# A quantised feed-forward stage: rounding and limits redistributed between two engines, and the maximum over partitions taken another way

## The chip, the core and the metric

The kernel runs as one program on one core of a Trainium2 chip. A core has five engines with their own instruction queues: TensorE (PE, matrix products and transposes), VectorE (DVE), ScalarE (ACT), GpSimd (POOL) and SyncE (SP, which issues most DMAs). They are ordered by semaphores alone. The metric is device time in microseconds of a whole execution, median of several runs; lower is better.

## The reference

A small language-model tower: 16 sequences of 256 tokens with 256 features, so 4096 rows. After an embedding with causal attention and an MLP, and a rotary attention, comes the stage that is changed, a feed-forward layer with simulated 8-bit quantisation. It is followed by a recurrent layer and a ternary MLP. The changed stage, with `x` the layer-normalised rows:

```python
def _act_fake_quant(x, clip_factor):
    scale = jax.nn.sigmoid(clip_factor) * jnp.max(jnp.abs(x)) / QMAX
    return jnp.clip(_ste_round(x / scale), -QMAX - 1.0, QMAX) * scale
...
xq = _act_fake_quant(x, clip_x[0])
gate = jnp.einsum('bsh,ih->bsi', xq, _weight_fake_quant(w_gate))
up = jnp.einsum('bsh,ih->bsi', xq, _weight_fake_quant(w_up))
h = _act_fake_quant(jax.nn.silu(gate) * up, clip_down[0])
return jnp.einsum('bsi,hi->bsh', h, _weight_fake_quant(w_down))
```

The maximum is one number over the whole tensor, so nothing can be rounded before all rows have been seen: once before the gate and up products (704 hidden channels), and once more between them and the down product.

## The kernel before

The rows stay in SBUF in `H`, 128 partitions by 32 tiles of 256 features. The stage works on 8 groups (`GROUPS`) of 4 tiles, 512 rows each, and on 6 blocks (`IB`) of 128 hidden channels. It has two parts with a barrier between them.

The first part starts with the maximum. The rotary stage has left each row's mean, reciprocal deviation, highest and lowest value, so VectorE forms the maximum of each partition in five small instructions (`top`, line 1760), GpSimd takes the maximum over the 128 partitions (`partition_all_reduce`, line 1700), and VectorE derives the scale `sx`, its reciprocal `ix`, and the per-row and per-channel factors `rinv` and `gsc` (lines 1762 to 1765). Then for each group:

- VectorE quantises the group (`quantise`, lines 1726 to 1737): per tile it subtracts the mean and multiplies by `rinv`, then over all four tiles at once it applies both limits, adds the number MAGIC (1.5 times 2^23, which rounds an f32 to an integer) and subtracts it again into bf16.
- TensorE transposes the group (`turn`, line 1678), ScalarE copies the result to SBUF (`turned`, line 1707).
- For each of 6 blocks TensorE forms gate and up (line 1690), ScalarE takes Silu of gate (line 1714), VectorE multiplies up by it into `hid` (line 1743) and takes the largest absolute value of the block (line 1746). The buffers of gate, up and Silu hold two blocks, so TensorE and ScalarE can be two blocks ahead of VectorE at most.

The order on each engine is written out: VectorE quantises group g+1 after block 0 of group g, TensorE transposes it before block 3, ScalarE copies it after block 3. `groups` runs group 0 and group 7 as straight code and the six between in a hardware loop, two groups to a turn.

The second part takes the maximum of `hmax` over the partitions in the same way, and then for each group: VectorE scales and limits `hid` in two instructions of 128x3072 (`clip`, lines 1796 and 1798), ScalarE takes MAGIC off into bf16 (line 1816), TensorE forms the down product in 24 matrix products (line 1826), VectorE multiplies it by the scales into `scaled` (line 1808), and GpSimd adds that to `H` (line 1781). VectorE's order is clip of group g+2, then `scaled` of group g. There is one buffer `scaled`, so a group's multiplication waits for GpSimd's addition of the group before.

Of the kernel before, what the change touches and what calls it, by code (L numbers as in the profile page):

```python
# [15 lines left out]
P = 128  # L16
# [624 lines left out]
GT = 4  # L641
# [981 lines left out]
def quantised_mlp(nc, sem, H, k):  # L1623

    W = GT * P
    with ExitStack() as ctx:
# [4 lines left out]
        mean, rs, hi, lo = (k[n] for n in ("mean", "rs", "hi", "lo"))  # L1631
        magic = sb("magic", [P, 1], F32)
        drow2 = sb("drow2", [P, D], F32)
        top = sb("top", [P, 1], F32)
        topall = sb("topall", [P, 1], F32)
# [3 lines left out]
        rinv = sb("rinv", [P, TILES], F32)  # L1639

        d_chain, top_ready, all_ready = (s_(n) for n in ("d_chain", "top_ready", "all_ready"))
        xi_ready, xt_done, xt_ready, g_done, u_done = (s_(n) for n in ("xi_ready", "xt_done", "xt_ready", "g_done", "u_done"))
        sil_ready, hid_ready, x_chain = (s_(n) for n in ("sil_ready", "hid_ready", "x_chain"))
        ready, x_maxed = s_("ready"), s_("x_maxed")

        xq = sb("xq", [P, GT, D], F32)
        xr = sb("xr", [P, GT, D], F32)
# [5 lines left out]
        hq = sb("hq", [P, 2, IB, W], BF16)  # L1653
# [3 lines left out]
        with ExitStack() as inner:  # L1657
# [3 lines left out]
            psU = pw("psU", [P, 2, W], F32)  # L1661
            def groups(eng, group):

                group(0, 0, False)
                with eng.Fori(0, (GROUPS - 2) // 2) as pair:
                    group(pair * 2 + 1, 1, False)
                    group(pair * 2 + 2, 0, False)
                group(GROUPS - 1, (GROUPS - 1) % 2, True)

            with nc.Block() as block:  # L1670
                @block.tensor
                def _(pe):
# [51 lines left out]
                def _(dve):  # L1724
                    def quantise(g):
                        for t in range(GT):
                            i = dve.tensor_scalar(xq[:, t, :], H[:, bass.ds(g * GT + t, 1), :],
                                                  mean[:, bass.ds(g * GT + t, 1)], rinv[:, bass.ds(g * GT + t, 1)],
                                                  ALU.subtract, ALU.mult)
                        i.then_inc(x_chain, 1)  # L1730
                        dve.wait_ge(x_chain, 3 * g + 1)
                        dve.tensor_scalar(xr[:, :, :], xq[:, :, :], QMAX, -QMAX - 1, ALU.min, ALU.max).then_inc(x_chain, 1)
                        dve.wait_ge(x_chain, 3 * g + 2)
                        dve.tensor_scalar(xr[:, :, :], xr[:, :, :], MAGIC, None, ALU.add).then_inc(x_chain, 1)
                        dve.wait_ge(x_chain, 3 * g + 3)
# [25 lines left out]
                    dve.wait_ge(all_ready, 1)  # L1761
# [749 lines left out]
```

## Time and profile before

| what | value |
|---|---|
| median of three runs | 2117.29 us (2116.39 to 2119.46) |
| the profiled execution's own time | 2119.0 us |
| its span, first to last instruction | 2117.2 us |
| mean granted TensorE clock | 0.932 |
| busy share of PE, DVE, ACT, POOL | 85%, 67%, 57%, 23% |
| first part of the stage: from the partition maxima to the last block maximum | 1515.9 to 1627.7 us |
| second part: to GpSimd's last addition | 1628.0 to 1687.0 us |

The shares are averages over six stages. The changed stage is some 172 us of the span, and there the picture differs from the page's: from 1515 to 1628 us VectorE is busy 94.4 of 113 us, TensorE 66.6 and ScalarE 41.4; from 1628 to 1688 us VectorE 50.0 of 60 us, TensorE 31.1, GpSimd 26.7 and ScalarE 22.8. Granted clock 1.00 is TensorE's level of 2.4 GHz, 0.50 that of 1.2 GHz; a value between them is a stretch that saw both. Lengths of matrix products contain a modelled tail.

### The profile page before, as it was taken

The numbers are of one execution on the slowest core, as the hardware profiler recorded it, in microseconds if no ns is written. First come the engines' busy times: TensorE is split into PE (matmuls) and PEld (weight loads), VectorE is DVE, ScalarE is ACT, GpSimd is POOL, SyncE is SP. The second block draws the span as 40 slices with busy tenths as digits, with TensorE's granted clock in tenths as the row PEclk, the third lists the DMA queues.
The fourth block names the chain that finished last, engine by engine and source line by source line (L and its number), as shares of the span: only waits on it lengthen the run. The fifth ranks groups of instructions, "written<-read, shape, count | busy, mean of one in ns | idle before, by whom it ended". The sixth has DMA issues, their size and how long they took to land. (4 is left out here: it accounts for less than half of the span.)

```text
span 2117.2 us, 37949 instructions
## 1 busy us (share of the span) xinstructions
PE 1802.2 (85%) x11500; PEld 1326.4 (63%) x11500; DVE 1425.3 (67%) x4807; ACT 1198.3 (57%) x3247; POOL 477.1 (23%) x685
## 2 busy tenths in 40 slices
PE   6999999999999999599997999999565577765555
PEld 5788888888888887366665677677322366643333
DVE  5566666666666665252226888888599778878884
ACT  3455555555555555123226989988534343338887
POOL 6222222222222220200003333344000511112221
PEclk9999999999999999799999999999877789976776
DMA  8100000000000000500000000000000000000000
GB/s 200 18 1 1 0 0 0 1 0 1 0 1 0 0 0 1 210 1 1 0 1 1 1 0 0 0 0 0 1 0 0 0 1 0 0 1 13 22 20 25
DMA packets 17196, 27.74 MB, mean 13 GB/s; under 512 B 3024, under 2 KB 13904, under 8 KB 16720
## 3 DMA queue, kind: packets, MB, share of 16 engines
q1 hardware_dynamic: 15568, 22.53, 3.0%
q0 software_dynamic: 1536, 4.20, 1.5%
q8 instruction: 32, 0.52, 0.1%
q14 instruction: 60, 0.49, 0.1%
HBM read 22.52 MB, written 4.19 MB: 13 GB/s over the span
## 5 line engine op out<-in xcount | busy, mean ns | idle before, releaser
L505 ACT ACTIVATE t_pr<-t_sm,t_nmx 128x256 f32<-128x256 f32 x512 | 253.2, 496 | 89.4 <-DVE t_nmx L366 89.4
L366 DVE CUSTOM_DVE_ANT_0 t_sm<-t_ring,t_mask 128x256 f32<-128x256 f32 x512 | 181.5, 420 | 150.0 <-issue 99.7
L258 PE MATMUL t_ring<-t_xT,t_wqk 128*128 128x256 f32 x1024 | 233.6, 382 | 0.7 <-ACT t_xT L522 0.7
L258 PEld LDWEIGHTS t_ring<-t_xT,t_wqk 128*128 128x128 f32 x1024 | 191.2, 192 | 24.5 <-ACT t_xT L522 1.1
L514 ACT ACTIVATE t_at<-t_ring,t_bv 128x256 f32<-128x256 f32 x128 | 53.6, 470 | 255.1 <-PE t_ring L303 255.1
L383 DVE TENSOR_SCALAR t_pr<-t_pr,t_rsu 128x256 f32<-128x256 f32 x512 | 147.0, 351 | 4.6
L899 ACT ACTIVATE m_hid<-m_psH,m_bias 128x512 f32<-128x512 f32 x64 | 44.0, 687 | 176.6 <-PE m_psH L821 176.6
L1579 ACT ACTIVATE r_pr<-r_sm,r_nmx 128x256 f32<-128x256 f32 x256 | 130.4, 509 | 14.3 <-DVE r_nmx L1453 14.3
L821 PE MATMUL m_psH<-m_xT,m_w 128*128 128x512 f32 x256 | 123.7, 607 | 8.3 <-ACT m_xT L891 8.3
L528 ACT ACTIVATE t_pT<-t_ring 128x512 f32<-128x512 f32 x256 | 129.1, 581 | 0.0
L278 PE MATMUL t_ring<-t_qk 64*128 64x256 f32 x1024 | 128.2, 390 | 0.8 <-DVE t_qk L375 0.8
L268 PE MATMUL t_ring<-t_wv,t_xT 128*128 128x256 f32 x512 | 127.8, 393 | 0.0
L303 PE MATMUL t_ring<-t_pT,t_vs 128*64 128x256 f32 x1024 | 124.7, 385 | 2.4 <-ACT t_vs L533 2.4
L1451 DVE CUSTOM_DVE_ANT_0 r_sm<-r_psS,kr_mask 128x256 f32<-128x256 f32 x256 | 106.7, 417 | 24.0 <-PE r_psS L1299 20.7
L291 PE MATMUL t_ring<-t_ident,t_pr 128*128 128x128 f32 x1024 | 122.4, 273 | 0.0
L313 PE MATMUL t_psO<-t_wo,t_at 128*128 128x256 f32 x512 | 121.1, 380 | 0.9 <-ACT t_at L514 0.9
L831 PE MATMUL m_psO<-m_w,m_hid 128*128 128x256 f32 x512 | 121.3, 380 | 0.0
L291 PEld LDWEIGHTS t_ring<-t_ident,t_pr 128*128 128x128 f32 x1024 | 115.9, 141 | 6.9 <-issue 0.6
L831 PEld LDWEIGHTS m_psO<-m_w,m_hid 128*128 128x128 f32 x512 | 96.3, 190 | 37.6 <-issue 23.4
L278 PEld LDWEIGHTS t_ring<-t_qk 64*128 64x128 f32 x1024 | 93.7, 187 | 34.1 <-issue 24.2
L951 DVE TENSOR_TENSOR m_out<-m_psO,m_bias 128x256 f32<-128x256 f32 x32 | 11.3, 417 | 148.2 <-PE m_psO L831 148.2
L268 PEld LDWEIGHTS t_ring<-t_wv,t_xT 128*128 128x128 f32 x512 | 93.1, 192 | 26.5 <-issue 16.2
(276 smaller groups left out, 4137.6 us busy)
## 6 DMA issues: line engine op xcount, KB each, us to landing
out_dram<-b_res SPq DMA_DIRECT2D x16, 256.0 KB, 2.1
m_w<-in_mlp_W_dram SPq DMA_DIRECT2D x2, 1024.0 KB, 6.2
m_braw<-in_ter_w_dram SPq DMA_DIRECT2D x2, 1024.0 KB, 13.8
t_tokb<-in_tok_x_dram SPq DMA_DIRECT2D x1, 1920.0 KB
t_wqk<-in_tok_Wq_dram SPq DMA_DIRECT2D x4, 256.0 KB, 4.1
t_wqk<-in_tok_Wk_dram SPq DMA_DIRECT2D x4, 256.0 KB, 4.8
t_wv<-in_tok_Wv_dram SPq DMA_DIRECT2D x4, 256.0 KB, 5.2
t_wo<-in_tok_Wo_dram SPq DMA_DIRECT2D x1, 1024.0 KB
```

What stands on the lines that cost most here:

```text
L258: m = pe.matmul(out[:, j * T:(j + 1) * T], wqk[:, u, j, k, i * P:(i + 1) * P], xT[:, k, :], start=(k == 0), stop=(k == KB - 1))
L268: m = pe.matmul(out[:, t * 2 * P:(t + 1) * 2 * P], xT[:, k, t * P:(t + 1) * P], wv[:, u, k, :], start=(k == 0), stop=(k == KB - 1))
L278: m = pe.matmul(outs[h][0][:, t * T:(t + 1) * T], qk[h * DH:(h + 1) * DH, i, 0, t * P:(t + 1) * P], qk[h * DH:(h + 1) * DH, i, 1, :], star ...
L291: m = pe.transpose(out[:, k * T + t * P:k * T + (t + 1) * P], pr[:, par, i, h * NT + t, k * P:(k + 1) * P], ident[:, :])
L303: m = pe.matmul(out[h * DH:(h + 1) * DH, i * T:(i + 1) * T], vs[:, u % 2, k, c:c + DH], pT[:, i, h, k, :], start=(k == 0), stop=(k == NT - ...
L366: m = dve.tensor_tensor_reduce(sm[:, i, j, :], ps_in[:, t * T:(t + 1) * T], mask[:, par, t, :], -1.0, UNSET, ALU.add, ALU.min, nmx[:, i, j ...
L383: m = dve.tensor_scalar(pr[:, par, i, j, :], pr[:, par, i, j, :], rsu[:, i, j:j + 1], None, ALU.mult)
L505: m = nc.scalar.activation(pr[:, par, i, j, :], sm[:, i, j, :], ACT.Exp, bias=nmx[:, i, j:j + 1], scale=-1.0, accum_out=su[:, i, j:j + 1])
L528: nc.scalar.activation(pT[:, i, h, :, :].rearrange("p k t -> p (k t)"), ps_in[:, :], ACT.Copy).then_inc(done, 1)
L821: m = pe.matmul(psH[:, j % 2, :], w1[:, kb, j * P:(j + 1) * P], xT[:, kb, :], start=(kb == 0), stop=(kb == KB - 1))
L831: m = pe.matmul(psO[:, t, :], hid[:, j % 2, t * P:(t + 1) * P], w2[:, j, :], start=(j == 0 and t % 2 == 0), stop=(j == FB - 1), skip_group ...
L1579: nc.scalar.activation(pr[:, par, h, 0:T], sm[:, par, h, 0:T], ACT.Exp, bias=nmx[:, par, h, 1:2], scale=-1.0, accum_out=su[:, 1, blk, h, f ...
```

## The change

The centring moves from VectorE to ScalarE: one activation per tile computes `H` times `rinv` plus `nmr`, where `nmr` is minus the mean times `rinv` (one new small VectorE instruction). VectorE rounds with one instruction (MAGIC added and taken off, result in bf16) and limits the bf16 integers with a second. ScalarE is given the rows of group g+2 after its Silu of block 4 of group g, and those of groups 0 and 1 before everything else. The block maxima are taken over two blocks at a time, after every second block. The loop in `groups` becomes straight code on all engines. The maximum over partitions no longer goes to GpSimd: TensorE transposes `top` to one row, VectorE reduces that row to `peak`, and TensorE multiplies a row of ones by `peak`, which puts it on every partition. In the second part ScalarE scales `hid` and adds MAGIC in place, and VectorE then applies the upper limit and takes MAGIC off into bf16, and applies the lower limit in bf16 in place. `hq` has three buffers instead of two.

```diff
-                group(0, 0, False)
-                with eng.Fori(0, (GROUPS - 2) // 2) as pair:
-                    group(pair * 2 + 1, 1, False)
-                    group(pair * 2 + 2, 0, False)
-                group(GROUPS - 1, (GROUPS - 1) % 2, True)
+                for g in range(GROUPS):
+                    group(g, g % 2, g == GROUPS - 1)
...
+                    pe.wait_ge(top_ready, 1)
+                    pe.transpose(psP[0:1, 0:P], top[:, :], ident[:, :]).then_inc(top_turned, 1)
+                    pe.wait_ge(peak_ready, 1)
+                    pe.matmul(psP[:, P:P + 1], ones[0:1, :], peak[0:1, :], start=True, stop=True).then_inc(top_spread, 1)
                     turn(0)
                     groups(pe, gate_up)
-
-                @block.gpsimd
-                def _(pool):
-                    pool.wait_ge(top_ready, 1)
-                    pool.partition_all_reduce(topall[:, :], top[:, :], P, bass.bass_isa.ReduceOp.max).then_inc(all_ready, 1)
...
+                    def scaled_rows(g):
+                        need(act, x_chain, g)
+                        for t in range(GT):
+                            c = g * GT + t
+                            i = nc.scalar.activation(xq[:, t, :], H[:, c, :], ACT.Identity, bias=nmr[:, c:c + 1],
+                                                     scale=rinv[:, c:c + 1])
+                        i.then_inc(xq_ready, 1)
...
                             if m == 3 and not last:
                                 turned(g + 1, 1 - slot)
-
+                            if m == 4 and g + 2 < GROUPS:
+                                scaled_rows(g + 2)
+
+                    act.wait_ge(ready, 1)
+                    scaled_rows(0)
+                    scaled_rows(1)
                     turned(0, 0)
-                    act.wait_ge(ready, 1)
                     groups(act, group)
...
                     def quantise(g):
-                        for t in range(GT):
-                            i = dve.tensor_scalar(xq[:, t, :], H[:, bass.ds(g * GT + t, 1), :],
-                                                  mean[:, bass.ds(g * GT + t, 1)], rinv[:, bass.ds(g * GT + t, 1)],
-                                                  ALU.subtract, ALU.mult)
-                        i.then_inc(x_chain, 1)
-                        dve.wait_ge(x_chain, 3 * g + 1)
-                        dve.tensor_scalar(xr[:, :, :], xq[:, :, :], QMAX, -QMAX - 1, ALU.min, ALU.max).then_inc(x_chain, 1)
-                        dve.wait_ge(x_chain, 3 * g + 2)
-                        dve.tensor_scalar(xr[:, :, :], xr[:, :, :], MAGIC, None, ALU.add).then_inc(x_chain, 1)
-                        dve.wait_ge(x_chain, 3 * g + 3)
+
+                        dve.wait_ge(xq_ready, g + 1)
+                        dve.tensor_scalar(xr[:, :, :], xq[:, :, :], MAGIC, -MAGIC, ALU.add, ALU.add).then_inc(x_chain, 1)
+                        dve.wait_ge(x_chain, g + 1)
                         need(dve, xt_done, g)
-                        dve.tensor_scalar(xi[:, :, :], xr[:, :, :], -MAGIC, None, ALU.add).then_inc(xi_ready, 1)
+                        dve.tensor_scalar(xi[:, :, :], xr[:, :, :], QMAX, -QMAX - 1, ALU.min, ALU.max).then_inc(xi_ready, 1)
...
-                        dve.wait_ge(hid_ready, n + 1)
-                        dve.tensor_reduce(hmax[:, m, bass.ds(g, 1)], hid[:, m, bass.ts(g, W)], AX.X, ALU.max,
-                                          apply_absolute_value=True).then_inc(x_maxed, 1)
+                        if m % 2 == 1:
+                            dve.wait_ge(hid_ready, n + 1)
+                            dve.tensor_reduce(hmax[:, m - 1:m + 1, g], hid[:, m - 1:m + 1, g * W:(g + 1) * W], AX.X, ALU.max,
+                                              apply_absolute_value=True).then_inc(x_maxed, 1)
...
-                    dve.wait_ge(all_ready, 1)
-                    c.link(dve.tensor_scalar(sx[:, :], topall[:, :], sig[:, 0:1], 1.0 / QMAX, ALU.mult, ALU.mult))
+                    dve.memset(ones[0:1, :], 1.0)
+                    dve.wait_ge(top_turned, 1)
+                    dve.tensor_reduce(peak[0:1, :], psP[0:1, 0:P], AX.X, ALU.max).then_inc(peak_ready, 1)
+                    dve.wait_ge(top_spread, 1)
+                    c.link(dve.tensor_scalar(sx[:, :], psP[:, P:P + 1], sig[:, 0:1], 1.0 / QMAX, ALU.mult, ALU.mult))
...
+                    dve.scalar_tensor_tensor(nmr[:, :], mean[:, :], -1.0, rinv[:, :], ALU.mult, ALU.mult)
...
                     def clip(g):
-                        h = hid[:, :, g * W:(g + 1) * W]
-                        dve.tensor_scalar(h, h, ix[:, :], QMAX, ALU.mult, ALU.min).then_inc(clipped, 1)
-                        dve.wait_ge(clipped, 2 * g + 1)
-                        dve.tensor_scalar(h, h, -QMAX - 1, MAGIC, ALU.max, ALU.add).then_inc(clipped, 1)
+
+                        dve.wait_ge(rounded, g + 1)
+                        need(dve, y_done, g - 2)
+                        q = hq[:, g % 3, :, :]
+                        dve.tensor_scalar(q, hid[:, :, g * W:(g + 1) * W], MAGIC + QMAX, -MAGIC, ALU.min, ALU.add
+                                          ).then_inc(clipped, 1)
+                        dve.wait_ge(clipped, g + 1)
+                        dve.tensor_scalar(q, q, -QMAX - 1, None, ALU.max).then_inc(hq_ready, 1)
...
+                    act.wait_ge(ready2, 1)
                     for g in range(GROUPS):
-                        act.wait_ge(clipped, 2 * g + 2)
-                        need(act, y_done, g - 1)
-                        nc.scalar.activation(hq[:, g % 2, :, :], hid[:, :, g * W:(g + 1) * W], ACT.Identity,
-                                             bias=magic[:, :]).then_inc(hq_ready, 1)
+                        h = hid[:, :, g * W:(g + 1) * W]
+                        nc.scalar.activation(h, h, ACT.Identity, bias=magic[:, :], scale=ix[:, :]).then_inc(rounded, 1)
```

The second part's maximum is changed like the first, with its own semaphores and `ready2` raised by the reciprocal `ix`.

ScalarE at the start of the first part and in group 0 (`q_xT` is the copied transposed group, `q_sil` Silu of gate, `q_xq` the centred rows). Before:

```order
L1707 ACTIVATE q_xT<-q_psX 128x1024
L1714 ACT_TABLE_LOAD
L1714 ACTIVATE q_sil<-q_psG,q_gsc 128x512 x4
L1707 ACTIVATE q_xT<-q_psX 128x1024
L1714 ACTIVATE q_sil<-q_psG,q_gsc 128x512 x2
```

After:

```order
L1714 ACTIVATE q_xq<-H,q_nmr,q_rinv 128x256 x8
L1708 ACTIVATE q_xT<-q_psX 128x1024
L1723 ACT_TABLE_LOAD
L1723 ACTIVATE q_sil<-q_psG,q_gsc 128x512 x4
L1708 ACTIVATE q_xT<-q_psX 128x1024
L1723 ACTIVATE q_sil<-q_psG,q_gsc 128x512
L1714 ACTIVATE q_xq<-H,q_nmr,q_rinv 128x256 x4
L1723 ACTIVATE q_sil<-q_psG,q_gsc 128x512 x5
```

Eight centring activations now stand ahead of the first copy, and four of them stand between the Silu of block 4 and that of block 5. There is one table load as before.

VectorE in group 0, from the first block to the last of the group (`q_hid` is the hidden block, `q_hmax` its maxima, `q_xr` and `q_xi` the rounded rows). Before:

```order
L1743 SCALAR_TENSOR_TENSOR q_hid<-q_psU,q_gsc,q_sil 128x512
L1746 TENSOR_REDUCE q_hmax<-q_hid 128x1
L1727 TENSOR_SCALAR q_xq<-H,k_mean,q_rinv 128x256 x4
L1732 TENSOR_SCALAR q_xr<-q_xq 128x1024
L1734 TENSOR_SCALAR q_xr<-q_xr 128x1024
L1737 TENSOR_SCALAR q_xi<-q_xr 128x1024
L1743 SCALAR_TENSOR_TENSOR q_hid<-q_psU,q_gsc,q_sil 128x512
L1746 TENSOR_REDUCE q_hmax<-q_hid 128x1
```

After:

```order
L1750 SCALAR_TENSOR_TENSOR q_hid<-q_psU,q_gsc,q_sil 128x512
L1741 TENSOR_SCALAR q_xr<-q_xq 128x1024
L1744 TENSOR_SCALAR q_xi<-q_xr 128x1024
L1750 SCALAR_TENSOR_TENSOR q_hid<-q_psU,q_gsc,q_sil 128x512
L1754 TENSOR_REDUCE q_hmax<-q_hid 128x2
L1750 SCALAR_TENSOR_TENSOR q_hid<-q_psU,q_gsc,q_sil 128x512 x2
L1754 TENSOR_REDUCE q_hmax<-q_hid 128x2
```

Two instructions stand where seven stood, and one maximum of two blocks follows two multiplications.

VectorE in the second part, from the clip of group 2 on (`q_scaled` is the scaled down product, `q_hq` the integers for TensorE). Before:

```order
L1796 TENSOR_SCALAR q_hid<-q_hid,q_ix 128x6x512
L1798 TENSOR_SCALAR q_hid<-q_hid 128x6x512
L1808 TENSOR_TENSOR q_scaled<-q_psD,q_drow 128x256 x4
L1796 TENSOR_SCALAR q_hid<-q_hid,q_ix 128x6x512
L1798 TENSOR_SCALAR q_hid<-q_hid 128x6x512
```

After:

```order
L1813 TENSOR_SCALAR q_hq<-q_hid 128x3072
L1816 TENSOR_SCALAR q_hq<-q_hq 128x3072
L1826 TENSOR_TENSOR q_scaled<-q_psD,q_drow 128x256 x4
L1813 TENSOR_SCALAR q_hq<-q_hid 128x3072
L1816 TENSOR_SCALAR q_hq<-q_hq 128x3072
```

The order is the same; the two clip instructions now write the bf16 tensor, and the second also reads it.

## Rows read from the trace of the kernel before

**Rows 1.** Timeline, first maximum: start, length (us), engine, line, operation [idle before, releaser].

```profile
1521.00 0.38 POOL L1700 PARTITION_ALL_REDUCE q_topall<-q_top  x1 [6.84 <-issue]
...
1521.41 0.21 DVE L1762 TENSOR_SCALAR q_sx<-q_topall,k_sig 128x1 f32<-128x1 f32 x1 [5.34 <-POOL q_topall L1700]
...
1522.14 0.23 DVE L1765 TENSOR_SCALAR q_gsc<-k_wsc,q_sx 128x12 f32<-128x12 f32 x1
...
1526.97 1.02 ACT L1707 ACTIVATE q_xT<-q_psX 128x1024 bf16<-128x1024 bf16 x1 [19.93 <-PE q_psX L1678]
...
1529.17 1.28 ACT L1714 ACT_TABLE_LOAD   x1 [1.18 <-PE q_psG L1690]
...
1531.26 0.75 DVE L1743 SCALAR_TENSOR_TENSOR q_hid<-q_psU,q_gsc,q_sil 128x512 f32<-128x512 f32 x1 [5.42 <-ACT q_sil L1714]
```

**Rows 2.** Timeline, four f32 transposes in a row in the next stage.

```profile
1691.14 1.12 PE L1909 MATMUL l_psX<-k_ident,l_xn 128*128 128x128 f32 x4 [8.68 <-DVE l_xn L2018]
```

**Rows 3.** Timeline, gate and up product: straight code, the loop, the end.

```profile
1542.21 0.74 DVE L1743 SCALAR_TENSOR_TENSOR q_hid<-q_psU,q_gsc,q_sil 128x512 f32<-128x512 f32 x1
...
1542.98 0.69 DVE L1746 TENSOR_REDUCE q_hmax<-q_hid 128x1 f32<-128x512 f32 x1
...
1543.59 0.74 DVE L1743 SCALAR_TENSOR_TENSOR q_hid<-q_psU,q_gsc,q_sil 128x512 f32 x1
...
1543.65 0.69 ACT L1714 ACTIVATE q_sil<-q_psG,q_gsc 128x512 f32<-128x512 f32 x1 [0.55 <-PE q_psG L1690]
...
1548.68 1.04 PE L1678 MATMUL q_psX<-k_identb,q_xi 128*128 128x128 bf16 x8 [3.26 <-DVE q_xi L1737]
...
1556.11 0.74 DVE L1743 SCALAR_TENSOR_TENSOR q_hid<-q_psU,q_gsc,q_sil 128x512 f32 x1
...
1626.96 0.69 DVE L1746 TENSOR_REDUCE q_hmax<-q_hid 128x1 f32<-128x512 f32 x1
```

**Rows 4.** Groups of VectorE instructions by form: busy, mean ns, idle before.

```profile
L1746 DVE TENSOR_REDUCE q_hmax<-q_hid 128x1 f32<-128x512 f32 x12 | 8.2, 686 | 0.4
...
L1737 DVE TENSOR_SCALAR q_xi<-q_xr 128x1024 bf16<-128x1024 f32 x8 | 5.6, 694 | 0.3
...
L995 DVE TENSOR_REDUCE m_lim<-m_raw 128x2 f32<-128x1536 f32 x1 | 1.7, 1743 | 0.0
```

**Rows 5.** Timeline, ScalarE with scale and bias per partition, two later stages.

```profile
1721.16 0.99 ACT L1995 ACTIVATE l_oT<-l_psB,k_lvec 128x256 f32<-128x256 f32 x2
...
1936.10 2.37 ACT L2273 ACTIVATE b_hf<-b_h,b_magic,b_fac 128x1024 f32<-128x1024 f32 x2 [0.21 <-DVE b_fac L2310]
```

**Rows 6.** Windows, TensorE: stretch, length, busy (instructions), granted clock, DMA, GB/s.

```profile
1548.00:1549.00 1.00, 0.32 (x4) 0.50 0.00 0
...
1617.20:1625.40 8.20, 6.21 (x24) 1.00 0.00 0
...
1757.00:1758.00 1.00, 0.00 (x0) 1.00 0.00 0
```

**Rows 7.** Timeline, second maximum and down product.

```profile
1628.74 0.21 DVE L1790 TENSOR_SCALAR q_sx<-q_topall,k_sig 128x1 f32<-128x1 f32 x1 [0.56 <-POOL q_topall L1778]
...
1633.22 2.85 ACT L1816 ACTIVATE q_hq<-q_hid,q_magic 128x3072 bf16<-128x3072 f32 x1 [7.67 <-DVE q_hid L1798]
...
1634.95 1.76 DVE L1798 TENSOR_SCALAR q_hid<-q_hid 128x3072 f32<-128x3072 f32 x1
...
1640.91 1.42 DVE L1808 TENSOR_TENSOR q_scaled<-q_psD,q_drow 128x256 f32<-128x256 f32 x4 [0.68 <-PE q_psD L1826]
...
1647.80 1.40 DVE L1808 TENSOR_TENSOR q_scaled<-q_psD,q_drow 128x256 f32<-128x256 f32 x4
...
1649.13 1.81 DVE L1796 TENSOR_SCALAR q_hid<-q_hid,q_ix 128x3072 f32<-128x3072 f32 x1
...
1649.29 3.85 POOL L1781 TENSOR_TENSOR H<-H,q_scaled 128x1024 f32<-128x1024 f32 x1 [3.02 <-DVE q_scaled L1808]
...
1650.97 3.79 DVE L1798 TENSOR_SCALAR q_hid<-q_hid 128x3072 f32<-128x3072 f32 x1
```

More of the change, by code:

```diff
@@ L1631, in quantised_mlp @@
         mean, rs, hi, lo = (k[n] for n in ("mean", "rs", "hi", "lo"))
+        ident = k["ident"]
         magic = sb("magic", [P, 1], F32)
+        ones = sb("ones", [P, P], F32)
+        peak = sb("peak", [P, 1], F32)
         drow2 = sb("drow2", [P, D], F32)
         top = sb("top", [P, 1], F32)
-        topall = sb("topall", [P, 1], F32)
         sx = sb("sx", [P, 1], F32)
@@ L1639, in quantised_mlp @@
         rinv = sb("rinv", [P, TILES], F32)
-        d_chain, top_ready, all_ready = (s_(n) for n in ("d_chain", "top_ready", "all_ready"))
+        nmr = sb("nmr", [P, TILES], F32)
+        d_chain, top_ready, top_turned, peak_ready, top_spread = (s_(n) for n in ("d_chain", "top_ready", "top_turned", "peak_ready", "top_spread"))
         xi_ready, xt_done, xt_ready, g_done, u_done = (s_(n) for n in ("xi_ready", "xt_done", "xt_ready", "g_done", "u_done"))
         sil_ready, hid_ready, x_chain = (s_(n) for n in ("sil_ready", "hid_ready", "x_chain"))
-        ready, x_maxed = s_("ready"), s_("x_maxed")
+        ready, x_maxed, xq_ready = s_("ready"), s_("x_maxed"), s_("xq_ready")
         xq = sb("xq", [P, GT, D], F32)
-        xr = sb("xr", [P, GT, D], F32)
+        xr = sb("xr", [P, GT, D], BF16)
         xi = sb("xi", [P, GT, D], BF16)
@@ L1652, in quantised_mlp @@
         hmax = sb("hmax", [P, IB, GROUPS], F32)
-        hq = sb("hq", [P, 2, IB, W], BF16)
+        hq = sb("hq", [P, 3, IB, W], BF16)
         scaled = sb("scaled", [P, GT, D], F32)
@@ L1771, in quantised_mlp @@
             psD = inner.enter_context(nc.psum_tensor("q_psD", [P, 2, GT, D], F32))
+            psP = inner.enter_context(nc.psum_tensor("q_psP2", [P, 512], F32))
             hq_ready, y_done, y_read, sc_done, r_done = (s_(n) for n in ("hq_ready", "y_done", "y_read", "sc_done", "r_done"))
-            clipped, chain2, top2, all2 = (s_(n) for n in ("clipped", "chain2", "top2", "all2"))
+            rounded, clipped, chain2 = (s_(n) for n in ("rounded", "clipped", "chain2"))
+            top2, turned2, peak2, spread2, ready2 = (s_(n) for n in ("top2", "turned2", "peak2", "spread2", "ready2"))
             with nc.Block() as block:
@@ L1812, in _ @@
                 def _(act):
+                    act.wait_ge(ready2, 1)
                     for g in range(GROUPS):
-                        act.wait_ge(clipped, 2 * g + 2)
-                        need(act, y_done, g - 1)
-                        nc.scalar.activation(hq[:, g % 2, :, :], hid[:, :, g * W:(g + 1) * W], ACT.Identity,
-                                             bias=magic[:, :]).then_inc(hq_ready, 1)
+                        h = hid[:, :, g * W:(g + 1) * W]
+                        nc.scalar.activation(h, h, ACT.Identity, bias=magic[:, :], scale=ix[:, :]).then_inc(rounded, 1)
                 @block.tensor
                 def _(pe):
+                    pe.wait_ge(top2, 1)
+                    pe.transpose(psP[0:1, 0:P], top[:, :], ident[:, :]).then_inc(turned2, 1)
+                    pe.wait_ge(peak2, 1)
+                    pe.matmul(psP[:, P:P + 1], ones[0:1, :], peak[0:1, :], start=True, stop=True).then_inc(spread2, 1)
                     for g in range(GROUPS):
@@ L1825, in _ @@
                             for m in range(IB):
-                                i = pe.matmul(psD[:, g % 2, t, :], hq[:, g % 2, m, t * P:(t + 1) * P], dT[:, m, :],
+                                i = pe.matmul(psD[:, g % 2, t, :], hq[:, g % 3, m, t * P:(t + 1) * P], dT[:, m, :],
                                               start=(m == 0), stop=(m == IB - 1))
```

13 lines of the change are left out of this document (7 added, 6 removed).

## The prediction

> **What bounds the kernel now.** I read the page first, then the timeline of the changed stage, then the groups by form for prices, the windows of TensorE for its clock, and the timeline of two later stages for operations that the stage lacks. Only the changed stage can move, so everything is argued from it.
>
> At the head VectorE stands idle 5.34 us until GpSimd's maximum comes, and GpSimd's own idle time before it is put down to nothing but its issue [rows 1]. In the gate and up product VectorE is the bound: the multiplication of block 0 starts at 1543.59 in group 1 and at 1556.11 in group 2, 12.52 us for a group, nearly without a gap, while TensorE waits up to 3.26 us for the quantised rows and comes back at 1.2 GHz [rows 3, 6]. A block costs VectorE 0.77 + 0.61 = 1.38 us in straight code (multiplication to its maximum, maximum to the next multiplication) [rows 3].
>
> In the second part the period between two `scaled` is 6.89 us, again VectorE's, but it holds a piece of GpSimd. The second clip takes 1.76 us when GpSimd is idle and 3.79 us when it follows GpSimd's addition, and that addition, which starts 0.16 us after the first clip, is itself held up to 3.85 us [rows 7]. They run in turn, and about 2.03 us of GpSimd's work lies on VectorE's path. **A rule beside it:** the Trainium skill, page "SBUF — State Buffer", section "Who interferes with whom", says that VectorE in a two-port mode and GpSimd take a shared pair of ports for a whole instruction and the other blocks fully; the trace agrees, and by that rule this piece stays however short the second clip becomes, so the sum by it is the one below.
>
> **The change part by part.**
>
> *Head, first maximum.* GpSimd's 5.34 us wait goes [rows 1]. In its place VectorE waits for a one-column transpose, reduces 128 numbers, and waits for a product of one column. No row shows these alone: four f32 transposes took 1.12 us [rows 2], so one hop is between 0.28 and 1.12; I take 0.45 for each hop with its semaphores and 0.3 for the reduction, 1.2 to 1.3 in all (ends 0.9 to 2.5). Gain 4.0 us.
>
> From `sx` to the first multiplication the trace has 1531.26 - 1521.41 = 9.85 us. Now: `sx` to the end of `gsc` 0.96, as before; `nmr` adds 0.24; four centring activations, rounding 0.69 [rows 4], then four more activations (the buffer `xq` is single, so they wait for the rounding), since ScalarE's first copy stands behind them, then the copy 1.02, the table load 1.28, Silu 0.69. The price of a centring activation: the pair with scale and bias at 256 columns took 0.99 us from PSUM, 0.44 for the further one; the pair of 1024 columns from SBUF took 2.37 [rows 5], 1.185 each, less 768 columns at 0.93 ns (2.85 us over 3072 [rows 7]) gives 0.47. I take 0.50 to the next and 2.1 us for four. So 0.96 + 0.24 + 2.1 + 0.69 + 2.0 + 1.02 + 1.28 + 0.69 and four hops of 0.05 is 9.2. The table load no longer waits 1.18 us for gate [rows 1], since the wait for `ready` has gone from there, which is what pays for the second four activations. Gain 0.7. Head: 4.7.
>
> *A group of the gate and up product, VectorE.* Six multiplications stay. Two in a row cost 0.66 to the next, as a maximum does (0.69 long, 0.61 to the next [rows 3]); the second is followed by its maximum after 0.77. A maximum of 1024 lies half way between 686 and 1743 ns [rows 4], 1.22, 1.14 to the next. Three pairs are 3 x (0.66 + 0.77 + 1.14) = 7.7 us. Rounding in one instruction, f32 in, bf16 out, is the form of row L1737, 0.69, 0.73 to the next that depends on it. The limits read and write bf16, and no instruction of the trace does. Its ends are the part of such an instruction that doesn't grow with the columns (0.694 us at 1024 and 1.76 at 3072 [rows 4, 7] leave 0.16) and the same form in f32, 0.69; data of half the width, so I take the middle, 0.43, or 0.35 to the next. Sum 8.8. The Trainium skill, page "VectorE: DVE Perf Modes", section "The perf-mode tier table (the rule you actually need)", gives 693 ns for 2048 bf16 columns against 1227 in f32; by that the estimate for 1024 columns is 0.43 and the sum is the same.
>
> *The same group, ScalarE.* Four activations now stand between Silu of block 4 and of block 5. From the end of the multiplication of block 2 (T) it takes 0.70 until Silu of block 4 starts (1542.95 to 1543.65 [rows 3]), because gate may only then be written; Silu goes on at T + 1.3, the rows until T + 3.3, Silu of block 5 until T + 4.0, and the multiplication of block 5 starts at T + 4.05. VectorE alone would be there at T - 0.08 + 0.77 + 1.14 + 0.66 = T + 2.5. So a new wait of 1.55 us comes into each of groups 0 to 5, behind which VectorE's maximum and the next group's blocks queue, and TensorE for its free buffers. A group takes 10.35; group 6, without rows to centre, 8.8; group 7, without rounding, 7.7. Sum 6 x 10.35 + 8.8 + 7.7 = 78.6, against 1627.65 - 1531.26 = 96.4 before [rows 1, 3]. This contains the loop's own cost, as straight code's pitch was used throughout.
>
> *TensorE.* It needs its clock. At 2.4 GHz 24 products had 6.21 us of busy time in a stretch of 8.20 us [rows 6], so it fits into 10.35 with about 4 us of idle in pieces of at most 1.35 us. The clock fell behind a gap of 3.26 us [rows 3, 6] and stayed full over an idle microsecond [rows 6]. It will start the part at 1.2 GHz and may dip now and then: I allow 1.5 us (ends 0 and 14, the rival below). Gain of the product: 96.4 - 78.6 - 1.5 = 16.3.
>
> *Second part.* The maximum over partitions goes from 0.56 us [rows 7] to 1.3: lost 0.75. From `sx` to the first `scaled` it was 1640.91 - 1628.74 = 12.17. Now two small instructions (0.46), three ScalarE activations of 2.85, the first 2.95 with its scale pointer, the clip of group 2 with 1.76 + 0.96, and two hops: 11.9. Gain 0.25. The first clip is now the form without a pointer, 1.76 instead of 1.81; the second, bf16, lies between 0.16 and 1.76, middle 0.96. The period becomes 6.89 - 0.05 - 0.80 = 6.04; there are five with a clip in them. Gain 4.25. The last two, without a clip, are GpSimd's chain and stay. ScalarE runs ahead with 2.85 per group, hidden under 6.04. Second part: 3.75.
>
> **Sum.** 4.7 + 16.3 + 3.75 = 24.75. The profiled execution took 2119.0 us with a span of 2117.2, so it would take 2094.25; it lies 1.7 above the median of the three runs, and against that median (2117.29) the change gives 2092.5.
>
> **The rivals.**
>
> *bf16 without a gain.* The bf16 limits take as long as in f32: 0.27 more in seven groups and 0.8 in five periods, some 6 us: 2098.5. For it: no row shows the operation. Against: half the bytes.
>
> *The clock stays down.* If TensorE keeps falling to 1.2 GHz in most groups, its 6.21 us per group become at most 12.4, against 10.35: 7 x 2 = 14 us: 2106.5. For it: the clock did fall once per group before; against: the long gap that preceded it, the wait for quantised rows, is gone.
>
> *GpSimd's piece goes too.* If the short bf16 clip slips in ahead of GpSimd's addition, up to 2.03 us of each of five periods goes as well: 2082.5. For it: GpSimd and VectorE start within 0.16 us of each other. Against: before, GpSimd was next in turn each time, as the second clip waits for the first.
>
> *It doesn't do what it says.* bf16 instructions run at one column a cycle, as the maximum does (1.22 at 1024, and by the same slope 3.33 at 3072): 0.79 in eight groups and 2.37 in eight clips, 25 us: 2117.5, no change.
>
> *Slower: straight code has to be fetched.* Six groups per engine were three turns of one loop, and are now six copies. If each new copy made an engine wait as GpSimd's issue did (6.84 us [rows 1]), six would cost 41 us: 2133. It decides from 24.75 / 6 = 4.1 us per copy. Against: groups 0 and 7 are straight code already and group 0 ran without such a wait [rows 3].
>
> **How the numbers follow.** Forecast 58%, its own range 2088 to 2098; bf16 without a gain 14%; clock 10%; GpSimd's piece gone 9%; no change 4%; slower 5%. The 8 in 10 range must hold the forecast and most of the bf16 and clock cases and reach towards the low one: 2085 to 2106. What a measurement of this kernel can tell from no change is about 0.2%, 4.2 us; all cases but the last two are faster by more than that: faster 0.91, same 0.04, slower 0.05.
>
> **What would show it.** In the profile after: `sx` about 1.3 us behind the partition maxima; first multiplication 9.2 us after `sx`; group pitch 10.3 to 10.5 us with a wait of about 1.5 us of VectorE on Silu before block 5, and none on the rounded rows; bf16 limits 0.43 and 0.96 us; granted clock near 1.00 between the groups; `scaled` every 6.0 us with the second clip stretched by about 2 us behind GpSimd. A pitch of 12 us or a clock near 0.5 would make the forecast wrong, as would a wait of VectorE on centring.

## The result, and the profile after

The changed kernel takes 2091.4 us (median of four runs, 2089.42 to 2092.01) against 2117.33 for the kernel before (2116.39 to 2119.46): the ratio is 0.9875, 95% interval 0.9857 to 0.9892. The forecast of 2092.5 us was 1.1 us off.

The profiled execution took 2089.42 us (span 2087.6), 29.6 less than that of before, but not all of that belongs to the change: `top` starts at 1513.50 instead of 1515.89, behind code that is the same in both. Over all the traces of this study that start lies between 1513.4 and 1515.9, and what follows the stage takes between 428.7 (addition on VectorE) and 431.9 us (straight code alone) in code that no version changes. So the parts are measured inside the stage, from the start of `top` to the next stage's first GpSimd instruction: 171.97 us before, 145.13 after.

| part of the stage, us | before | after | gain | forecast |
|---|---|---|---|---|
| end of `top` to `sx` | 5.33 | 1.41 | 3.92 | 4.0 |
| `sx` to the first multiplication | 9.85 | 9.03 | 0.82 | 0.7 |
| gate and up product, to the end of its last maximum | 96.39 | 78.09 | 18.30 | 16.3 |
| second maximum, end of `top` to `sx` | 0.57 | 1.39 | -0.82 | -0.75 |
| `sx` to the first `scaled` | 12.17 | 11.78 | 0.39 | 0.25 |
| five periods of `scaled` | 34.39 | 30.10 | 4.29 | 4.25 |
| rest of the stage | 13.27 | 13.33 | -0.06 | 0 |
| whole | 171.97 | 145.13 | 26.84 | 24.75 |

The head, from the timeline of the kernel after (start, length, engine, line, operation, tiles; in brackets the idle time before and what ended it), answers to [rows 1]:

```profile
1513.50 0.19 DVE L1768 TENSOR_REDUCE q_top<-k_hi 128x1 f32<-128x32 f32 x1
1513.74 0.37 PE L1697 MATMUL q_psP<-k_ident,q_top 128*1 128x128 f32 x1 [6.24 <-DVE q_top L1768]
1514.15 0.28 DVE L1771 TENSOR_REDUCE q_peak<-q_psP 1x1 f32<-1x128 f32 x1 [0.34 <-PE q_psP L1697]
1514.48 0.58 PE L1699 MATMUL q_psP<-q_peak,q_ones 1*128 1x1 f32 x2 [0.37 <-DVE q_peak L1771]
1515.10 0.22 DVE L1773 TENSOR_SCALAR q_sx<-q_psP,k_sig 128x1 f32<-128x1 f32 x1 [0.67 <-PE q_psP L1699]
...
1516.20 2.07 ACT L1714 ACTIVATE q_xq<-H,q_nmr,q_rinv 128x256 f32<-128x256 f32 x4 [11.55 <-DVE q_gsc L1777]
...
1519.04 2.08 ACT L1714 ACTIVATE q_xq<-H,q_nmr,q_rinv 128x256 f32<-128x256 f32 x4 [0.76 <-DVE q_xr L1741]
...
1522.03 1.28 ACT L1723 ACT_TABLE_LOAD   x1
...
1524.13 0.75 DVE L1750 SCALAR_TENSOR_TENSOR q_hid<-q_psU,q_gsc,q_sil 128x512 f32<-128x512 f32 x1 [4.67 <-ACT q_sil L1723]
```

The two hops took 0.37 and 0.58 us with 0.28 between them, and the table load stands directly behind ScalarE's copy without a wait.

A group of the gate and up product, same view (answers to [rows 3]); it starts with the multiplication at 1534.39 and the next with that at 1544.65:

```profile
1534.39 0.74 DVE L1750 SCALAR_TENSOR_TENSOR q_hid<-q_psU,q_gsc,q_sil 128x512 f32<-128x512 f32 x1
1535.05 0.68 DVE L1741 TENSOR_SCALAR q_xr<-q_xq 128x1024 bf16<-128x1024 f32 x1
...
1535.77 0.43 DVE L1744 TENSOR_SCALAR q_xi<-q_xr 128x1024 bf16<-128x1024 bf16 x1
...
1540.05 2.06 ACT L1714 ACTIVATE q_xq<-H,q_nmr,q_rinv 128x256 f32<-128x256 f32 x4
...
1540.60 0.74 DVE L1750 SCALAR_TENSOR_TENSOR q_hid<-q_psU,q_gsc,q_sil 128x512 f32<-128x512 f32 x1
...
1542.02 1.24 ACT L1723 ACTIVATE q_sil<-q_psG,q_gsc 128x512 f32<-128x512 f32 x2
1542.72 0.75 DVE L1750 SCALAR_TENSOR_TENSOR q_hid<-q_psU,q_gsc,q_sil 128x512 f32<-128x512 f32 x1 [1.39 <-ACT q_sil L1723]
1543.51 1.22 DVE L1754 TENSOR_REDUCE q_hmax<-q_hid 128x2 f32<-128x1024 f32 x1
...
1544.65 0.74 DVE L1750 SCALAR_TENSOR_TENSOR q_hid<-q_psU,q_gsc,q_sil 128x512 f32<-128x512 f32 x1
```

VectorE has one gap, 1.39 us, and it ends with a Silu that stood behind four centring activations. Groups 0 to 5 take 10.25 to 10.26 us, group 6 takes 8.77. TensorE's clock in the product, from the windows (stretch, its length, busy time of PE, granted clock, DMA share, GB/s), first after:

```profile
1524.10:1602.30 78.20, 51.07 (x244) 1.00 0.00 1
```

and the same stretch of before:

```profile
1531.30:1627.60 96.30, 62.35 (x241) 0.82 0.00 0
```

The second part, from the timeline of after (answers to [rows 7]):

```profile
1615.91 1.41 DVE L1826 TENSOR_TENSOR q_scaled<-q_psD,q_drow 128x256 f32<-128x256 f32 x4
1617.24 1.75 DVE L1813 TENSOR_SCALAR q_hq<-q_hid 128x3072 bf16<-128x3072 f32 x1
1617.40 3.80 POOL L1793 TENSOR_TENSOR H<-H,q_scaled 128x1024 f32<-128x1024 f32 x1 [105.63 <-DVE q_scaled L1826]
1619.02 3.00 DVE L1816 TENSOR_SCALAR q_hq<-q_hq 128x3072 bf16<-128x3072 bf16 x1
1621.95 1.40 DVE L1826 TENSOR_TENSOR q_scaled<-q_psD,q_drow 128x256 f32<-128x256 f32 x4
```

The period is 6.04 us here and 6.02 in the mean of five. The bf16 clip is as long as 3.00 us behind GpSimd's addition; where GpSimd is idle, at 1609.43, it takes 0.96.

### The profile page after: what moved, and what is told of

It is laid out like the page before. It is cut to its first block and busy times, and to the rows that moved or that the text cites. A ratio compares the mean times of both kernels' runs of the same rounds, so it can differ in the third digit from the quotient of the medians.

```text
span 2087.6 us, 37656 instructions
## 1 busy us (share of the span) xinstructions
PE 1790.4 (86%) x11506; PEld 1319.8 (63%) x11506; DVE 1396.1 (67%) x4747; ACT 1212.9 (58%) x3279; POOL 477.2 (23%) x683
```

## The experiments

The runs' times are medians, each with its ratio to the kernel before on the same chip; the stage and its parts are read from each run's trace. The kernel before took 2118.3 to 2118.6 us beside these runs and 2117.33 beside the changed kernel, so a difference between a run's time and the changed kernel's 2091.4 us can hold some 1 us that belongs to the rounds; the stage, read inside a trace, does not.

**The first maximum.** Only the maximum over partitions goes back to GpSimd, in both places:

```diff
-                    pe.transpose(psP[0:1, 0:P], top[:, :], ident[:, :]).then_inc(top_turned, 1)
...
-                    pe.matmul(psP[:, P:P + 1], ones[0:1, :], peak[0:1, :], start=True, stop=True).then_inc(top_spread, 1)
...
+                    pool.partition_all_reduce(topall[:, :], top[:, :], P, bass.bass_isa.ReduceOp.max).then_inc(all_ready, 1)
...
-                    dve.tensor_reduce(peak[0:1, :], psP[0:1, 0:P], AX.X, ALU.max).then_inc(peak_ready, 1)
...
```

> The changed kernel with both maxima over partitions back on GpSimd, all else as changed. Theory (the head's 4 us came from GpSimd's wait, and the second maximum lost 0.8): the wait of sx goes from 1.4 back to about 5.3 us in the first part and from 1.4 back to about 0.6 in the second, so 3.1 us longer than the changed kernel, about 2094.5. Rival (another wait was behind GpSimd's, so the head gains nothing from it): the same as the changed kernel within 1 us.

Measured 2095.21 us, 0.9892 (0.9876 to 0.9909): 3.8 us above the changed kernel. The timeline of this run:

```profile
1518.75 0.38 POOL L1703 PARTITION_ALL_REDUCE q_topall<-q_top  x1 [6.75 <-issue]
1519.16 0.21 DVE L1772 TENSOR_SCALAR q_sx<-q_topall,k_sig 128x1 f32<-128x1 f32 x1 [5.25 <-POOL q_topall L1703]
```

The instruction itself is 0.38 us long. The profile puts the time before it down to GpSimd's issue, that is, to nothing that it shows; what fills that time stays open. The second use in the same run lets `sx` start 0.56 us after `top`. So the way through TensorE gains 3.84 at the first place and loses 0.83 at the second. The stage is 4.10 longer, of which 1.13 lies in the product, whose first group takes 11.06 us; TensorE's granted clock in the product is 0.87 instead of 1.00. It is at its lower level at the start of each of groups 0 to 5. From the windows of this run, most of group 0 and the stretch behind it:

```profile
1531.90:1538.50 6.60, 4.37 (x22) 1.00 0.00 0
1538.70:1541.90 3.20, 2.73 (x9) 0.50 0.00 0
```

No idle piece of TensorE in this product is longer than 1.02 us, as in the changed kernel. The falls cost little: groups 1 to 5 take 10.26 to 10.37 us instead of 10.25.

**Straight code alone**, in the kernel before:

```diff
-                group(0, 0, False)
-                with eng.Fori(0, (GROUPS - 2) // 2) as pair:
-                    group(pair * 2 + 1, 1, False)
...
+                for g in range(GROUPS):
+                    group(g, g % 2, g == GROUPS - 1)
```

> The kernel before with nothing changed but the loop of the first part written out as straight code. Theory (the loop cost VectorE about 0.1 us per block, 1.49 against 1.38): a group goes from 12.5 to about 11.8 us, six groups, so 4 us faster than before, about 2113. Rival (straight code costs as much in fetching as the loop cost in register work): 2117 or slower.

Measured 2116.55 us, 0.9992 (0.9982 to 1.0002): in time no change that can be told, and nearer to the rival's 2117 than to the 2113 of the theory. The product fell from 96.39 to 93.62, 2.8 us where some 4 were expected. A block does cost VectorE 1.38 us instead of 1.49, so a group's own work is 11.75 us; the timeline shows what took the rest:

```profile
1547.65 1.03 PE L1675 MATMUL q_psX<-k_identb,q_xi 128*128 128x128 bf16 x8 [3.16 <-DVE q_xi L1734]
...
1552.20 0.75 DVE L1740 SCALAR_TENSOR_TENSOR q_hid<-q_psU,q_gsc,q_sil 128x512 f32<-128x512 f32 x1 [0.23 <-PE q_psU L1687]
...
1553.90 0.75 DVE L1740 SCALAR_TENSOR_TENSOR q_hid<-q_psU,q_gsc,q_sil 128x512 f32<-128x512 f32 x1 [0.23 <-PE q_psU L1687]
```

TensorE still stands 3.16 us for the rows, comes back at its lower level (a pair of products takes 1.06 us instead of 0.59), and VectorE, without the loop's cost, runs into it in every group: summed over groups 1 to 6, its starts come 2.4 us later than its own work alone would put them, against 1.3 in the loop. The granted clock of the product stays 0.82, as before. The rival of fetched code is out as a cause: groups 1 to 6 take 11.91 to 12.64 us, none more than 0.12 longer than its like in the loop.

**Centring back on VectorE**, everything else as changed:

```diff
-                            if m == 4 and g + 2 < GROUPS:
-                                scaled_rows(g + 2)
...
+                            i = dve.tensor_scalar(xq[:, t, :], H[:, c, :], mean[:, c:c + 1], rinv[:, c:c + 1],
+                                                  ALU.subtract, ALU.mult)
```

> The changed kernel with the centring back on VectorE (four instructions of 128x256 per group, 1.37 us), rounding, limits and all else as changed. Theory (what centring on ScalarE takes from VectorE comes back as the wait of the sixth block for its Silu, 1.38 us per group): pitch of a group 10.2 against 10.26, the wait on Silu before the sixth block gone, and the total within 2 us of the changed kernel. Rival (the move of the centring carries a good part of the gain): 1.37 us more in each of eight groups, 11 us longer, about 2102.

Measured 2093.14 us, 0.988 (0.9863 to 0.9896). The centring costs VectorE 1.38 us in this run's timeline, and the wait on Silu is gone:

```profile
1547.23 1.38 DVE L1729 TENSOR_SCALAR q_xq<-H,k_mean,q_rinv 128x256 f32<-128x256 f32 x4
...
1549.71 0.75 DVE L1742 SCALAR_TENSOR_TENSOR q_hid<-q_psU,q_gsc,q_sil 128x512 f32<-128x512 f32 x1
...
1551.16 0.69 ACT L1715 ACTIVATE q_sil<-q_psG,q_gsc 128x512 f32<-128x512 f32 x1 [2.46 <-PE q_psG L1692]
```

Groups 0 to 5 take 10.19 to 10.20 us against 10.25 to 10.26; only group 6, which has no wait in the changed kernel, is longer, 10.20 against 8.77. The four centring instructions cost VectorE 1.41 us to the next (1548.64 behind 1547.23 in the same view), and moving them gave 1.39 back as a wait: in six groups the move is worth nothing. That the two sizes are so close is chance.

**The rows dealt out**: the centring stays on ScalarE, two tiles after the Silu of block 2, one after block 4, one after block 5.

```diff
+ROWS_AT = {2: (0, 1), 4: (2,), 5: (3,)}
...
-                            if m == 4 and g + 2 < GROUPS:
-                                scaled_rows(g + 2)
+                            if m in ROWS_AT and g + 2 < GROUPS:
+                                scaled_rows(g + 2, ROWS_AT[m])
```

> The changed kernel with the four centring activations spread: two behind the Silu of the third block, one behind that of the fifth, one behind that of the sixth, instead of four behind the fifth. Theory (ScalarE has room for them, only their place makes VectorE wait): the wait before the sixth block goes, the pitch falls from 10.26 to 8.9 us, six groups, 8 us faster than the changed kernel, about 2083. Rival (ScalarE is the bound and the wait only moves to other blocks): pitch 10 us or more, 2090 or slower.

Measured 2085.09 us, 0.9844 (0.9828 to 0.986). The timeline has one activation before each late Silu and no wait on VectorE:

```profile
1549.50 0.59 ACT L1718 ACTIVATE q_xq<-H,q_nmr,q_rinv 128x256 f32<-128x256 f32 x1
...
1549.99 0.67 ACT L1728 ACTIVATE q_sil<-q_psG,q_gsc 128x512 f32<-128x512 f32 x1
1550.04 1.40 DVE L1755 SCALAR_TENSOR_TENSOR q_hid<-q_psU,q_gsc,q_sil 128x512 f32<-128x512 f32 x2
1550.56 0.59 ACT L1718 ACTIVATE q_xq<-H,q_nmr,q_rinv 128x256 f32<-128x256 f32 x1
```

Groups 0 to 6 take 8.77 to 8.79 us, the sum of VectorE's work that the prediction gave for a group without the wait (8.8), and the product 69.27 instead of 78.09. The stage is 8.73 us shorter, the medians differ by 6.3; in this run's trace the code before the stage took 2.1 us more than in the changed kernel's, and the code behind it 2.3.

**Maxima over single blocks**, and then this together with centring on VectorE:

```diff
-                        if m % 2 == 1:
...
+                        dve.tensor_reduce(hmax[:, m, g:g + 1], hid[:, m, g * W:(g + 1) * W], AX.X, ALU.max,
...
```

> The changed kernel with the block maxima taken block by block again. Theory (where the group waits 1.38 us for the Silu of the sixth block, the maximum of two blocks stands partly outside that wait, and single ones fall into it): the pitch of the first six groups 0.3 us shorter although VectorE has 0.6 us more to do, the last two groups 0.6 longer, in all within 1.5 us of the changed kernel. Rival (fewer maxima save their overhead on the path in every group): 0.57 us in eight groups, 4.6 us longer, about 2096.

> The changed kernel with two parts undone together: the centring on VectorE and the maxima block by block. Each undone alone changed the pitch of a group by -0.06 and -0.25 us. Theory (the two are alternatives: each undone alone is covered by the other's side, ScalarE's or VectorE's, and together nothing covers them): VectorE's own work sets the pitch, 8.28 + 1.38 + 1.08 = 10.73 us against 10.25, and the total is about 5.5 us longer than the changed kernel, about 2097. Rival (they are simply worth nothing): the pitch between 9.95 and 10.3, the total within 1.5 us of the changed kernel.

Single maxima alone: 2091.05 us, 0.9872 (0.9855 to 0.9888), the product 77.76 against 78.09. Both undone: 2098.11 us, 0.9906 (0.9889 to 0.9922), the product 84.98, groups of 10.76 to 11.12. So undoing centring costs the product 1.07, undoing the pairs -0.33, and undoing both 6.89. VectorE's own work explains it: a group without a wait is 8.77 in the changed kernel, 9.33 with single maxima (group 6 of that run), 10.20 with centring, which makes 10.76 with both undone (10.20 + 0.56). A group takes the longer of two paths: this work of VectorE, or, where the centring stands behind the Silu of block 4, the path over ScalarE, 10.0 us with single maxima and 10.26 in the changed kernel. The changed kernel and the single maxima alone are held by the second, centring alone by the first (10.20), and so each edit undone alone stays at 10.0 to 10.3. Up to 0.36 us in a group of the last run are left over, and they go with the clock. Two groups of it, 2 and then 5, from the windows:

```profile
1551.50:1562.20 10.70, 6.78 (x31) 1.00 0.00 0
1584.00:1595.00 11.00, 8.11 (x31) 0.84 0.00 0
```

Groups 2 and 3, at a granted clock of 1.00, take 10.76 us, as summed; the other five, at 0.79 to 0.85, take 10.93 to 11.12. Over the seven this is 1.3 of the 6.89 us.

**Limits on f32 numbers**, in both parts:

```diff
-        xr = sb("xr", [P, GT, D], BF16)
+        xr = sb("xr", [P, GT, D], F32)
...
-                        dve.tensor_scalar(q, q, -QMAX - 1, None, ALU.max).then_inc(hq_ready, 1)
+                        dve.tensor_scalar(q, h, -QMAX - 1, None, ALU.max).then_inc(hq_ready, 1)
```

> The changed kernel with both limits read in f32: the rounded rows stay f32, and in the second part the first clip writes f32 in place and the second writes bf16. Theory (both limits lie on VectorE's path, so bf16 is worth what the instructions get shorter by): 0.27 us in seven groups, 0.8 us in each of five periods, and 1.8 before the first down product is scaled, 7.5 us longer than the changed kernel, about 2099. Rival (the waits on ScalarE and GpSimd hide the difference): within 1.5 us of the changed kernel.

Measured 2100.49 us, 0.9918 (0.9901 to 0.9934). The period is 6.81 instead of 6.02, the first `scaled` comes 13.90 after `sx` instead of 11.78, and a group of the product takes 10.52 instead of 10.26. The bf16 limits are worth 9.1 us of time (8.1 when each version is taken against the kernel before of its own round) and 7.8 of the stage (152.89 against 145.13). This is the case of the first rival, which had priced them at some 6 and left out the 2.12 us before the first `scaled`.

**The second part alone**, in the kernel before:

```diff
-                        dve.tensor_scalar(h, h, ix[:, :], QMAX, ALU.mult, ALU.min).then_inc(clipped, 1)
...
+                        dve.tensor_scalar(q, q, -QMAX - 1, None, ALU.max).then_inc(hq_ready, 1)
...
+                        nc.scalar.activation(h, h, ACT.Identity, bias=magic[:, :], scale=ix[:, :]).then_inc(rounded, 1)
```

> The kernel before with the second part's clipping alone changed (ScalarE scales and adds MAGIC, VectorE limits into bf16, three buffers), its maximum still on GpSimd and the first part untouched. Theory (five periods of 6.02 instead of 6.88, and 0.4 until the first): 4.7 us faster than before, about 2112.6. Rival (the gain of the second part needs the first part's changes, or belongs to the clock): within 1 us of before.

Measured 2114.72 us, 0.9985 (0.9975 to 0.9994). The stage is 5.11 shorter in the profiled run (periods 6.01 to 6.03, first `scaled` after 11.78), 4.7 of them in the periods and before the first `scaled`; the median of ten runs is 3.6 lower; the interval of the ratio, 1.3 to 5.3 us, holds the expected 4.7.

**GpSimd's addition.** First it is given to VectorE, then left out, so that the down product never reaches the rows:

```diff
-                        pool.tensor_tensor(H[:, g * GT:(g + 1) * GT, :], H[:, g * GT:(g + 1) * GT, :], scaled[:, :, :],
-                                           ALU.add).then_inc(r_done, 1)
...
+                        dve.tensor_tensor(rows, rows, scaled[:, :, :], ALU.add).then_inc(r_done, 1)
```

> The changed kernel with the addition to H in the second part on VectorE instead of GpSimd. Theory (GpSimd's addition stops VectorE's second clip for 2.0 us per period, more than the 1.2 us that VectorE needs to do it itself): period 5.2 instead of 6.02 in five periods, 2.7 instead of 3.94 in the last two, 1.2 at the end, 8 us faster than the changed kernel, about 2083.5. Rival (VectorE is the bound, so work given to it only adds): 1.2 us in each of eight groups, about 2100.

> The changed kernel without the addition to H in the second part, so this part of the computation is left out and GpSimd does nothing there. Theory (GpSimd's addition and VectorE's clips exclude one another, and the addition lies on VectorE's path with 2.0 us): the second clip takes 0.96 instead of 3.0 us and the period is 1.33 + 1.75 + 0.96 = 4.0 us. Rival (TensorE or ScalarE is the next bound right behind): the period 4.5 us or more, with VectorE waiting for the down product.

On VectorE: 2084.37 us, 0.9841 (0.9825 to 0.9858), period 5.25. Its timeline:

```profile
1619.36 1.23 DVE L1823 TENSOR_TENSOR H<-H,q_scaled 128x1024 f32<-128x1024 f32 x1
1620.51 1.75 DVE L1806 TENSOR_SCALAR q_hq<-q_hid 128x3072 bf16<-128x3072 f32 x1
1622.29 0.96 DVE L1809 TENSOR_SCALAR q_hq<-q_hq 128x3072 bf16<-128x3072 bf16 x1
```

Left out, 2076.47 us in its one run, period 3.99, and the second clip is 0.96 throughout:

```profile
1616.57 1.41 DVE L1819 TENSOR_TENSOR q_scaled<-q_psD,q_drow 128x256 f32<-128x256 f32 x4
1617.90 1.75 DVE L1806 TENSOR_SCALAR q_hq<-q_hid 128x3072 bf16<-128x3072 f32 x1
1619.68 0.96 DVE L1809 TENSOR_SCALAR q_hq<-q_hq 128x3072 bf16<-128x3072 bf16 x1
1620.56 1.41 DVE L1819 TENSOR_TENSOR q_scaled<-q_psD,q_drow 128x256 f32<-128x256 f32 x4
```

The addition on GpSimd thus takes 6.02 - 3.99 = 2.03 us of VectorE's time per period, and on VectorE itself 5.25 - 3.99 = 1.26: the "other" engine costs the bound engine more than doing the work would. The Trainium skill, page "SBUF — State Buffer", section "Who interferes with whom", has VectorE in a two-port mode and GpSimd exclude each other for a whole instruction; the 3.00 against 0.96 us of the same clip agree.

**The best version** holds the rows dealt out and the addition on VectorE, the two diffs above together:

```diff
+ROWS_AT = {2: (0, 1), 4: (2,), 5: (3,)}
...
+                        dve.tensor_tensor(rows, rows, scaled[:, :, :], ALU.add).then_inc(r_done, 1)
```

> The changed kernel with both improvements: the centring activations spread as in the kernel with spread rows, and the addition to H on VectorE. Theory (they lie in different parts, so they add up): pitch 8.8 us in the first part, period 5.25 in the second, 15.5 us faster than the changed kernel, about 2076. Rival (one of the gains is TensorE's clock or a wait that both remove): 2081 or slower.

Measured 2076.89 us (2075.89 to 2078.64), 0.9807 (0.9791 to 0.9824): 14.5 us under the changed kernel, with a product of 69.27 and a period of 5.25. In the stage the two gains add up: 16.1 us together (129.05), 8.7 and 6.9 apart; the 0.5 over is the last period, 3.27 us in the run with the addition alone and 2.78 here.

## Why the prediction was right

The parts came as worked out, but the closeness of the total is partly luck: the stage gained 26.84 us where 24.75 were forecast, and the medians show 25.9 of them.

*Head.* As worked out: 1.41 us to `sx` (1.3 was taken), four centring activations in 2.07 (2.1), the first multiplication 9.03 after `sx` (9.2). The experiment with GpSimd shows that the whole wait belonged to that engine's first maximum. In the second place GpSimd's way, 0.56 us, is the cheaper one.

*VectorE's group.* Its prices hold: a two-block maximum takes 1.22 us, the bf16 limits 0.43 and 0.96, as the middle between the bounds had it, chosen for data of half the width. From the groups by form of after (line, engine, operation, shapes, count; busy us, mean ns; idle before):

```profile
L1754 DVE TENSOR_REDUCE q_hmax<-q_hid 128x2 f32<-128x1024 f32 x24 | 29.3, 1222 | 0.8
...
L1714 ACT ACTIVATE q_xq<-H,q_nmr,q_rinv 128x256 f32<-128x256 f32 x32 | 16.5, 588 | 12.3 <-DVE q_gsc L1777 11.6 <-DVE q_xr L1741 0.8
...
L1744 DVE TENSOR_SCALAR q_xi<-q_xr 128x1024 bf16<-128x1024 bf16 x8 | 3.4, 427 | 0.3
```

The Trainium skill, page "VectorE: DVE Perf Modes", section "The perf-mode tier table (the rule you actually need)", was the other way to that price, and its 693 ns for 2048 bf16 columns lies on the line between the measured 427 ns at 1024 and 0.96 us at 3072.

Set in a row, the runs split what the product lost, in us: 96.39 before, 93.62 with straight code, 84.98 with all but the centring and the pairs, 78.09 changed, 69.27 with the rows dealt out. The second step, 8.6 us, is rounding and limiting in two instructions instead of three, the limits in bf16 and the clock together; of these only the bf16 limits were undone by themselves, 0.27 us in a group.

*The new wait.* It came where it was put, block 5's Silu behind four activations, in six groups: 1.38 and 1.39 us against 1.55, so a group took 10.26 instead of 10.35. Without the activations there (rows dealt out) the wait is gone and a group falls to 8.78. Two other runs show what the wait hides. Block 5 of one group in the run with single maxima, then in the run with f32 limits:

```profile
1544.67 0.75 DVE L1750 SCALAR_TENSOR_TENSOR q_hid<-q_psU,q_gsc,q_sil 128x512 f32<-128x512 f32 x1 [0.58 <-ACT q_sil L1723]
...
1543.16 0.75 DVE L1750 SCALAR_TENSOR_TENSOR q_hid<-q_psU,q_gsc,q_sil 128x512 f32<-128x512 f32 x1 [1.38 <-ACT q_sil L1723]
```

The single maxima that stand behind block 2 fall into the wait, which shrinks from 1.39 to 0.58. The f32 limits stand ahead of block 2: they leave the wait as it is and lengthen the group by 0.27. That is the path of the prediction: VectorE as far as the multiplication of block 2, which frees the buffer of gate, then the Silu of block 4, the four activations and the Silu of block 5. The wait hides only what VectorE does between blocks 2 and 5.

*TensorE.* The clock term is the one that was mis-sized: 1.5 us were allowed for low stretches, and none were needed, since the granted clock was 1.00 over the product but for its first 0.7 us. With 0.6 from the pitch of six groups, less 0.1 for group 7, this is the 2.0 us by which the product gained more than forecast.

The rival in which the clock stays down did not come true, but the reason given against it, that the gap of 3.26 us is gone, is only half of what the runs show. The two runs that keep a gap of 3.16 to 3.26 us in groups 1 to 6 (straight code alone, second part alone) stay at 0.82 and 0.83. But the run with GpSimd's maximum had falls in groups 1 to 5 with no idle piece over 1.02 us, and the run with both edits undone had 2.16 us of idle in each of groups 1 to 6 and a granted clock of 1.00 in two of them, 0.84 to 0.85 in the others. So the long gap is not needed for a fall. Each version has one profiled execution, and whether these falls belong to the edits or to the execution stays open. What the falls cost is shown: with one in each of groups 1 to 5 and a longer low start in group 0, the product was 1.13 us longer, against 14 in the rival, which had taken all of the products at the lower level.

*Second part.* 6.04 was forecast for the period, 6.01 to 6.04 came, and the first `scaled` and the second maximum within 0.15. GpSimd's piece stayed, as argued from its turn behind the first clip; leaving the addition out shows its size, 2.03 us, the very figure of the prediction.

*Where single forecasts missed.* My expectation for straight code alone was 4 us and 2.8 came in the product, since taking time from VectorE alone let it run into TensorE at its low level. The prediction did not need this split: it summed VectorE's group with all the edits in it.

*Open.* Why code that is the same takes up to some 2.5 us more or less before the stage and 3.2 behind it, which also keeps the differences of medians from matching those of the stage to better than that; what GpSimd does in the wait before its first maximum; why the clock is lower in the product of the run with GpSimd's maximum, 0.87; and the third buffer of `hq`, which no run takes away.

## What to carry to other kernels

When work is moved off the bound engine, look at what stands behind it on the engine that takes it: here four activations in a row in front of one Silu gave back, in six groups of eight, nearly all that the move had taken away, and dealing them out between the Silus brought 8.8 us in the product. Price an edit in the group with all the others in it: undone singly, two edits here cost 1.1 and nothing, and undone together 6.9 us, since a group takes the longer of two paths, and only both together push VectorE's own work past what the other had cost. And an engine beside the bound one is not free if their instructions exclude each other: give the piece back to the bound engine when that costs it less.

## What the runs showed that was not expected

- The same addition of 128x1024 f32 costs VectorE's path 1.26 us on VectorE and 2.03 us on GpSimd.
- GpSimd's maximum over partitions is one instruction of 0.38 us, but its first use made VectorE wait 5.25 us and its second, some 90 us later, 0.56.
- An activation of 128x256 with scale and bias from SBUF pointers stands as 0.59 us alone, but four in a row took 2.07, so 0.49 to the next.
- With centring on VectorE, TensorE stood up to 1.4 us for the rows in groups 0 to 6, and its granted clock in the product was still 0.99; with GpSimd's maximum it stood at most 1.0 us, and the clock was 0.87.
